# Folding a weight unit on four column groups of TensorE, then turning it with four transposes

## The chip, the cores and the metric

The kernel runs on one core of a Trainium2 chip. The metric is the device time of one execution in microseconds (us), the median of several runs. Engines are named as in the profile: PE is TensorE, DVE is VectorE, ACT is ScalarE, POOL is GpSimd, SP is SyncE, and PEld is the weight load of TensorE.

## The reference

Every input is small but one: 32 integer matrices of 1024 x 1024, 128 MiB in all. They are summed with 32 coefficients into a change of a linear layer's weight, the layer is applied to 2048 tokens of 1024 numbers, and the tokens are added to the result.

```python
dW = jnp.einsum('i,ijk->jk', scale * wscale, wq.astype(f32)) + jnp.dot(scale, wzp.astype(f32))
W = weight + dW                     # (1024, 1024)
db = jnp.einsum('i,ij->j', scale * bscale, bq.astype(f32)) + jnp.dot(scale, bzp.astype(f32))
b = bias + db
return x + jnp.einsum('bsi,oi->bso', x, W) + b     # x is (32, 64, 1024)
```

## The kernel before

**Units.** The 1024 rows of the weight are cut into 16 units (`UNITS`) of 64 rows (`H`). The 32 matrices are loaded four at a time, so a unit takes eight ring tiles (`NF = 8`) of 128 partitions x 2048 integers, 1 MiB each. In a tile partition 4c + a holds the pair of rows 2c, 2c + 1 of the unit from matrix group a. So after the eight tiles of a unit are added up in `W[:, u % 2]`, each row of the weight is still spread over four neighbouring partitions: the four groups have to be added up, which is done by a product with `fold`, a 128 x 32 matrix of ones and zeros.

**Queues and order.** Nothing is scheduled by a tool: each engine has a list written by hand and semaphores between them.

- SP issues the ring's loads (L131). There are five buffers (`RING`), and the load of tile t waits until DVE has taken tile t - 5 (`summed`). After the last of them it issues one large store of the output (L142), and then two small ones (L145).
- DVE has one instruction per tile (L212): W = ring tile x coefficient + W. The first of a unit also waits until the unit before the last has been turned (`w_turned`), since W has two halves.
- PE and ACT do the rest of a unit. `turn_w` (L251) waits for the unit's sum; it takes 16 blocks of W, 128 x 128 each, as the stationary operand, with `fold` as the moving one (32 columns): each product adds the four groups and turns the block at once. `take_w` on ACT (L315) copies the result into `WT` and adds the constant `zp_sum`. Then PE makes the unit's products (L276): two banks, for each eight k-blocks, and for each of these two products with 512 tokens, one on the column group of PE for output partitions 0 to 63 and one on that for 64 to 127. ACT takes a bank out and adds the bias (`take_product`, L321), PE turns it back by four transposes (`turn_back`, L259), and ACT copies it to `y` (`take_result`, L326; for the last unit DVE does, L218).

An fp32 product stands in the trace as two matmul records: the 32 products of a unit as 64 records, the 16 of `turn_w` as 32. A transpose is one record.

Of the kernel before, what the change touches and what calls it, by code (L numbers as in the profile page):

```python
# [20 lines left out]
def cond_linear_residual(nc: bass.Bass, x, scale, wq, wscale, bq, bscale, zp, weight, bias, out):  # L21
# [20 lines left out]
    with ctx:  # L42
# [7 lines left out]
        xT = sb("xT", [P, KT, TOK])  # L50
        W = sb("W", [P, 2, SLOT])
        stage = sb("stage", [P, SLOT])
        WT = sb("WT", [P, 2, KT, H])
        yT = sb("yT", [P, 2, BANK])
        y = sb("y", [P, TT, OUT])
# [15 lines left out]
        b_col = sb("b_col", [P, UNITS])  # L71

        acc = ctx.enter_context(nc.psum_tensor("acc", [P, Q, BANK], F32))
        turn = ctx.enter_context(nc.psum_tensor("turn", [P, 2, KT * P], F32))

        tile_loaded = [sem(f"tile_loaded{s}") for s in range(RING)]
        x_loaded = [sem(f"x_loaded{i}") for i in range(TT // X_TILE)]
# [14 lines left out]
        x_turned = sem("x_turned")  # L92
        xT_ready = sem("xT_ready")
        summed = sem("summed")
        w_turned = sem("w_turned")
        WT_ready = sem("WT_ready")
        bank_done = sem("bank_done")
# [7 lines left out]

        b_rows = W[0:N + 1, 1, 0:OUT]
        bq_rows = W[0:N, 1, OUT:2 * OUT].bitcast(I32)

        def y_bank(u, b):

# [58 lines left out]
        @block.vector  # L169
        def _(dve):  # L170
            dve.wait_ge(picked, F)
            nc.vector.reduce_sum(fold[:, :], pick[:, :, :].rearrange("p a c -> p c a"), axis=AX.X).then_inc(setup, 1)  # L172
            nc.vector.reduce_sum(group[:, :], pick[:, :, :], axis=AX.X).then_inc(setup, 1)
            dve.wait_ge(coefs_loaded, 3 * 16)
            nc.vector.tensor_tensor(coef[:, :], scale_all[:, :], wscale_all[:, :], ALU.mult).then_inc(setup, 1)  # L175
            nc.vector.tensor_tensor(zp_terms[:, :], scale_all[:, :], zp_all[:, :], ALU.mult).then_inc(setup, 1)
            dve.wait_ge(setup, 4)

            nc.vector.tensor_scalar(coef_f[:, :], coef[:, 0:NF], group[:, 0:1], None, ALU.mult).then_inc(coef_ready, 1)
            nc.vector.reduce_sum(zp_sum[:, :], zp_terms[:, :], axis=AX.X).then_inc(setup, 1)  # L180
            for a in range(1, F):
                dve.wait_ge(coef_ready, a)
                nc.vector.scalar_tensor_tensor(
                    out=coef_f[:, :], in0=coef[:, a * NF:(a + 1) * NF], scalar=group[:, a:a + 1], in1=coef_f[:, :],
                    op0=ALU.mult, op1=ALU.add).then_inc(coef_ready, 1)
            dve.wait_ge(coef_ready, F)

            def bias_rows():
                dve.wait_ge(bias_loaded, 5 * 16)
                nc.vector.memset(b_coef[N:N + 1, :], 1.0).then_inc(b_rows_ready, 1)  # L190
                nc.vector.tensor_copy(zp_colf[:, :], zp_col[:, :]).then_inc(setup, 1)  # L191
                dve.wait_ge(setup, 6)
                nc.vector.tensor_scalar(b_rows[0:N, :], bq_rows[:, :], bscale_col[:, 0:1], zp_colf[:, 0:1],  # L193
                                        ALU.mult, ALU.add).then_inc(b_rows_ready, 1)

            for t in range(UNITS * NF):
                u, i = t // NF, t % NF
                part = W[:, u % 2, :]
                if i == 0:
                    dve.wait_ge(resid_added, 2 * (u + 1))  # L200
                    if u == 1:

                        dve.wait_ge(b_done, 1)
                    if u >= 2:

                        dve.wait_ge(w_turned, u - 1)
                if t == RING - 1:
                    bias_rows()
                dve.wait_ge(tile_loaded[t % RING], 16 * (t // RING + 1))  # L209
                if i:  # L210
                    dve.wait_ge(summed, t)  # L211
                nc.vector.scalar_tensor_tensor(  # L212
                    out=part, in0=ring[:, t % RING, :], scalar=coef_f[:, i:i + 1],
                    in1=part if i else stage[:, :], op0=ALU.mult, op1=ALU.add).then_inc(summed, 1)

            for b in range(PAIRS):
                dve.wait_ge(y_turned, (UNITS - 1) * PAIRS + b + 1)
                nc.vector.tensor_copy(y_bank(UNITS - 1, b), as_bank(UNITS - 1, b)).then_inc(banks_free, 1)  # L218

        @block.tensor  # L220
        def _(pe):
            pe.wait_ge(ident_ready, 1)
            for t in range(TT):
                if t % X_TILE == 0:
                    pe.wait_ge(x_loaded[t // X_TILE], 16)
                if t >= 2:
                    pe.wait_ge(xT_ready, t - 1)
                for k in range(KT):
                    mm = nc.tensor.transpose(turn[:, t % 2, k * P:(k + 1) * P],  # L229
                                             y[:, t, k * P:(k + 1) * P], ident[:, :])  # L230
                mm.then_inc(x_turned, 1)

            pe.wait_ge(b_rows_ready, 2)
            for u in range(UNITS):

                for p0 in range(0, P, H):
                    mm = nc.tensor.matmul(acc[p0:p0 + H, 0, u:u + 1], b_rows[:, u * H:(u + 1) * H], b_coef[:, :],  # L237
                                          start=True, stop=True)
            mm.then_inc(b_done, 1)
            pe.wait_ge(xT_ready, TT)  # L240
            pe.wait_ge(setup, 1)

            def turn_w(u):

                pe.wait_ge(summed, (u + 1) * NF)
                if u >= 2:
                    pe.wait_ge(WT_ready, u - 1)
                for k in range(KT):
                    for r in range(2):
                        at = (2 * k + r) * G  # L250
                        mm = nc.tensor.matmul(turn[:, u % 2, at:at + G],  # L251
                                              W[:, u % 2, r * IN + k * P:r * IN + (k + 1) * P], fold[:, :],
                                              start=True, stop=True)
                mm.then_inc(w_turned, 1)

            def turn_back(u, b):
                pe.wait_ge(yT_ready, u * PAIRS + b + 1)
                for t in range(QT):
                    mm = nc.tensor.transpose(acc[:, bank(u, b), t * P:(t + 1) * P], yT[:, b, t * P:(t + 1) * P],  # L259
                                             ident[:, :])  # L260
                mm.then_inc(y_turned, 1)

            turn_w(0)
            pe.wait_ge(b_taken, 1)
            for u in range(UNITS):

                pe.wait_ge(WT_ready, u + 1)
                for b in range(PAIRS):
                    if u >= 2:
                        pe.wait_ge(banks_free, (u - 2) * PAIRS + b + 1)  # L270
                    for k in range(KT):
                        if u == UNITS - 1 and b == 1 and k == 2:
                            turn_back(u, 0)
                        for h in range(2):
                            at = (2 * b + h) * BANK
                            mm = nc.tensor.matmul(acc[h * H:(h + 1) * H, bank(u, b), :], WT[:, u % 2, k, :],  # L276
                                                  xT[:, k, at:at + BANK], start=(k == 0), stop=(k == KT - 1))
                    mm.then_inc(bank_done, 1)
                if u + 1 < UNITS:
                    turn_back(u, 0)  # L280
                    turn_w(u + 1)
                turn_back(u, 1)

        @block.scalar
        def _(act):
# [17 lines left out]
            for t in range(TT):  # L303
                act.wait_ge(x_turned, t + 1)
                nc.scalar.copy(xT[:, :, t * P:(t + 1) * P],  # L305
                               turn[:, t % 2, :].rearrange("k (j p) -> k j p", p=P)).then_inc(xT_ready, 1)
            act.wait_ge(b_done, 1)
            nc.scalar.copy(b_col[:, :], acc[:, 0, 0:UNITS]).then_inc(b_taken, 1)  # L308
            act.wait_ge(b_taken, 1)
            act.wait_ge(setup, 5)  # L310

            def take_w(u):

                act.wait_ge(w_turned, u + 1)
                nc.scalar.activation(WT[:, u % 2, :, :].rearrange("k j (c r) -> k j c r", r=2),  # L315
                                     turn[:, u % 2, 0:KT * H].rearrange("k (j r c) -> k j c r", r=2, c=G),
                                     ACT.Identity, bias=zp_sum[:, 0:1]).then_inc(WT_ready, 1)

            def take_product(u, b):
                act.wait_ge(bank_done, u * PAIRS + b + 1)  # L320
# [3 lines left out]
            def take_result(u, b):  # L324
                act.wait_ge(y_turned, u * PAIRS + b + 1)
                nc.scalar.copy(y_bank(u, b), as_bank(u, b)).then_inc(banks_free, 1)  # L326

            take_w(0)
            for u in range(UNITS):
                take_product(u, 0)  # L330
                take_product(u, 1)
                if u + 1 < UNITS:
                    take_result(u, 0)
                    take_w(u + 1)
                    take_result(u, 1)


# [25 lines left out]
```

## Time and profile before

| what | value |
|---|---|
| median of 3 runs | 389.85 us (389.16 to 390.18) |
| the profiled execution, its own time | 387.96 us |
| its span | 385.9 us |
| PE, DVE, ACT, POOL busy | 90%, 79%, 17%, 9% of the span |
| moved by DMA | 155.65 MB, 403 GB/s over the span |

The span is what the profile sees from the first to the last instruction; the execution's own time is 2.06 us longer. The three runs that were timed are 1.2 to 2.2 us longer than the profiled execution.

### The profile page before, as it was taken

Reading aid. Unit: us, or ns where it says so; the run is one execution under the profiler, and the core shown is the slowest. Engines: PE = TensorE matmul, PEld = TensorE weight load, DVE = VectorE, ACT = ScalarE, POOL = GpSimd, SP = SyncE. Lnnn points to the kernel's source line nnn. Section 1 sums busy time; section 2 is a strip of 40 time slices with the busy share of each in tenths; the row PEclk is TensorE's granted clock in tenths of the full one; section 3 lists DMA queues with packets and bytes.
Section 4 is the critical chain, followed back from the end, with each engine's and each line's share of the span. In section 5 each row is a group of like instructions: output and inputs, shape, how many; then the busy total and the mean of one; then the engine's idle time right before and its main releaser. Section 6 shows DMA issues by size and latency. Waiting matters only on the chain.

```text
span 385.9 us, 4348 instructions
## 1 busy us (share of the span) xinstructions
PE 347.3 (90%) x1856; PEld 171.3 (44%) x1856; DVE 305.1 (79%) x142; ACT 64.8 (17%) x96; POOL 33.0 (9%) x44
## 2 busy tenths in 40 slices
PE   0990379999999999999999999999999999999994
PEld 0970373445444353535353536353443535353531
DVE  0018998989999898989898988989998999899200
ACT  1681000111111110202020202011111112020200
POOL 3000002020100102020202020100202020200000
PEclk9996557999898989898989999898989898989899
DMA  7999999999999999999999999999999999999953
GB/s 255 428 393 420 421 419 422 421 419 422 423 419 421 419 423 421 420 422 420 420 419 423 421 422 419 423 423 418 422 419 423 420 422 421 419 424 417 416 222 109
DMA packets 24564, 155.65 MB, mean 403 GB/s; under 512 B 3009, under 2 KB 5057, under 8 KB 7138
## 3 DMA queue, kind: packets, MB, share of 16 engines
q1 hardware_dynamic: 23872, 154.94, 97.2%
q10 hardware_dynamic: 674, 0.45, 0.4%
q8 instruction: 14, 0.23, 0.2%
q14 instruction: 4, 0.03, 0.0%
HBM read 146.99 MB, written 8.39 MB: 403 GB/s over the span
## 4 chain that ended last, share of the span: by engine, by line
DMA 60%; DVE 25%; PE 10%; issue 1%; SPq 1%; ACT 1%; DVEq 0%
DMA ring<-_itok_Bx4096x_dram 60%; DVE W L212 25%; PE acc L276 8%; PE turn L251 2%; SPq L131 1%; SPq L125 0%; PE acc L259 0%; ACT WT L315 0%; ACT yT L321 0%; DVE y L218 0%; DVEq L209 0%; DVEq L211 0%; DVE zp_colf L191 0%; DVE b_coef L190 0%; DVE W L193 0%
## 5 line engine op out<-in xcount | busy, mean ns | idle before, releaser
L212 DVE SCALAR_TENSOR_TENSOR W<-ring,coef_f,W 128x2048 f32<-128x2048 int32 x112 | 263.4, 2352 | 24.0 <-DMA ring<-_itok_Bx4096x_dram 13.6
L276 PE MATMUL acc<-xT,WT 128*64 128x512 f32 x1024 | 246.5, 643 | 4.9 <-ACT WT L315 4.9
L276 PEld LDWEIGHTS acc<-xT,WT 128*64 128x64 f32 x1024 | 77.0, 149 | 163.7 <-issue 155.8
L251 PE MATMUL turn<-fold,W 128*128 128x32 f32 x512 | 62.7, 283 | 6.3 <-DVE W L212 6.2
L251 PEld LDWEIGHTS turn<-fold,W 128*128 128x128 f32 x512 | 61.9, 201 | 7.4 <-issue 6.3
L321 ACT ACTIVATE yT<-acc,b_col 128x512 f32<-128x512 f32 x32 | 22.0, 688 | 230.2 <-PE acc L276 230.2
L167 POOL TENSOR_TENSOR stage<-stage,pick 128x32 f32<-128x32 f32 x32 | 29.7, 949 | 300.0 <-DMA stage<-in_L_cond_weight_dram 300.0
L212 DVE SCALAR_TENSOR_TENSOR W<-ring,coef_f,stage 128x2048 f32<-128x2048 int32 x16 | 37.6, 2352 | 11.6 <-DMA ring<-_itok_Bx4096x_dram 11.6
L229 PE MATMUL turn<-ident,y 128*128 128x128 f32 x128 | 18.6, 307 | 11.0 <-DMA y<-in_x_dram 10.2
L259 PE MATMUL acc<-ident,yT 128*128 128x128 f32 x128 | 21.5, 292 | 0.8 <-ACT yT L321 0.8
L229 PEld LDWEIGHTS turn<-ident,y 128*128 128x128 f32 x128 | 16.5, 159 | 12.8 <-issue 10.5
L259 PEld LDWEIGHTS acc<-ident,yT 128*128 128x128 f32 x128 | 15.2, 154 | 14.7 <-issue 13.0
L315 ACT ACTIVATE WT<-turn,zp_sum 128x512 f32<-128x512 f32 x16 | 11.0, 687 | 58.2 <-PE turn L251 58.2
L218 DVE COPY y<-acc 128x512 f32<-128x512 f32 x2 | 1.4, 692 | 22.0 <-PE acc L259 22.0
L326 ACT COPY y<-acc 128x512 f32<-128x512 f32 x30 | 17.4, 579 | 0.3 <-PE acc L259 0.2
L305 ACT COPY xT<-turn 128x1024 f32<-128x1024 f32 x16 | 15.8, 1014 | 6.9 <-PE turn L229 6.8
L237 PE MATMUL acc<-b_coef,W 33*64 33x1 f32 x64 | 3.6, 243 | 11.3 <-DVE W L193 11.3
L175 DVE TENSOR_TENSOR coef<-scale_all,wscale_all 128x32 f32<-128x32 f32 x1 | 0.2, 191 | 15.4 <-DMA zp_all<-in__lenS_dram 15.4
L237 PEld LDWEIGHTS acc<-b_coef,W 33*64 33x64 f32 x64 | 3.5, 222 | 11.5 <-DVE W L193 11.5
L172 DVE TENSOR_REDUCE fold<-pick 128x32 f32<-128x128 f32 x1 | 0.4, 369 | 4.0 <-POOL pick L159 4.0
L308 ACT COPY b_col<-acc 128x16 f32<-128x16 f32 x1 | 0.2, 173 | 13.9 <-PE acc L237 13.9
L305 ACT ACT_TABLE_LOAD x1 | 1.3, 1283 | 6.6 <-issue 6.6
(17 smaller groups left out, 6.2 us busy)
## 6 DMA issues: line engine op xcount, KB each, us to landing
ring<-_itok_Bx4096x_dram SPq DMA_DIRECT2D x128, 1024.0 KB, 10.6
y<-in_x_dram SPq DMA_DIRECT2D x4, 2048.0 KB, 15.8
out_dram<-y SPq DMA_DIRECT2D x1, 7168.0 KB, 26.8
stage<-in_L_cond_weight_dram SPq DMA_DIRECT2D x15, 256.0 KB, 10.0
out_dram<-y SPq DMA_DIRECT2D x2, 512.0 KB, 3.2
stage<-in_L_cond_weight_dram ACTq DMA_DIRECT2D x1, 256.0 KB, 19.6
W<-in_itok_Bx_dram ACTq DMA_DIRECT2D x1, 128.0 KB
scale_all<-in_condB_scale_dram ACTq DMA_DIRECT2D x1, 16.0 KB, 9.1
```

The source lines that it names most:

```text
L131: sp.dma_start(ring[:, t % RING, :], wq[i:N:NF, u * H:(u + 1) * H, :].rearrange("a (c r) k -> c a (r k)", r=2)).then_inc(tile_loaded[t % R ...
L167: nc.gpsimd.tensor_tensor(diag, diag, pick[:, 0, :], ALU.add).then_inc(resid_added, 1)
L212: nc.vector.scalar_tensor_tensor(out=part, in0=ring[:, t % RING, :], scalar=coef_f[:, i:i + 1], in1=part if i else stage[:, :], op0=ALU.mu ...
L229: mm = nc.tensor.transpose(turn[:, t % 2, k * P:(k + 1) * P], y[:, t, k * P:(k + 1) * P], ident[:, :])
L237: mm = nc.tensor.matmul(acc[p0:p0 + H, 0, u:u + 1], b_rows[:, u * H:(u + 1) * H], b_coef[:, :], start=True, stop=True)
L251: mm = nc.tensor.matmul(turn[:, u % 2, at:at + G], W[:, u % 2, r * IN + k * P:r * IN + (k + 1) * P], fold[:, :], start=True, stop=True)
L259: mm = nc.tensor.transpose(acc[:, bank(u, b), t * P:(t + 1) * P], yT[:, b, t * P:(t + 1) * P], ident[:, :])
L276: mm = nc.tensor.matmul(acc[h * H:(h + 1) * H, bank(u, b), :], WT[:, u % 2, k, :], xT[:, k, at:at + BANK], start=(k == 0), stop=(k == KT - 1))
L305: nc.scalar.copy(xT[:, :, t * P:(t + 1) * P], turn[:, t % 2, :].rearrange("k (j p) -> k j p", p=P)).then_inc(xT_ready, 1)
L315: nc.scalar.activation(WT[:, u % 2, :, :].rearrange("k j (c r) -> k j c r", r=2), turn[:, u % 2, 0:KT * H].rearrange("k (j r c) -> k j c r ...
L321: nc.scalar.activation(yT[:, b, :], acc[:, bank(u, b), :], ACT.Identity, bias=b_col[:, u:u + 1]).then_inc(yT_ready, 1)
L326: nc.scalar.copy(y_bank(u, b), as_bank(u, b)).then_inc(banks_free, 1)
```

## The change

`turn_w` did two things at once, adding the groups and turning. The change parts them. `add_w` makes four products with `fold` as the stationary operand and W as the moving one, 512 columns each; product j writes output partitions 32j to 32j + 31 of one bank, so each has a column group of PE of its own. ACT copies that bank to `folded` (new, 128 x 512) and adds `zp_sum` there (`take_folded`). `turn_w` is now four transposes of 128 x 128, and `take_w` is a plain copy whose write is in steps of two elements, where its read was before.

```diff
-                for k in range(KT):
-                    for r in range(2):
-                        at = (2 * k + r) * G
-                        mm = nc.tensor.matmul(turn[:, u % 2, at:at + G],
-                                              W[:, u % 2, r * IN + k * P:r * IN + (k + 1) * P], fold[:, :],
-                                              start=True, stop=True)
-                mm.then_inc(w_turned, 1)
...
+            def add_w(u):
                 pe.wait_ge(summed, (u + 1) * NF)
                 if u >= 2:
+                    pe.wait_ge(w_folded, u - 1)
+                for j in range(4):
+                    rows = W[:, u % 2, j % 2 * IN:(j % 2 + 1) * IN].rearrange("p (m h k) -> p h m k", h=2, k=P)
+                    mm = nc.tensor.matmul(turn[j * G:(j + 1) * G, u % 2, :], fold[:, :], rows[:, j // 2, :, :],
+                                          start=True, stop=True)
+                mm.then_inc(w_added, 1)
+
+            def turn_w(u):
+                pe.wait_ge(w_folded, u + 1)
+                if u >= 2:
                     pe.wait_ge(WT_ready, u - 1)
+                for m in range(KT // 2):
+                    mm = nc.tensor.transpose(turn[:, 2 + u % 2, m * P:(m + 1) * P], folded[:, m * P:(m + 1) * P],
+                                             ident[:, :])
                 mm.then_inc(w_turned, 1)
...
                 if u + 1 < UNITS:
+
+                    add_w(u + 1)
                     turn_back(u, 0)
                     turn_w(u + 1)
                 turn_back(u, 1)
...
+            def take_folded(u):
+                act.wait_ge(w_added, u + 1)
+                if u:
+                    act.wait_ge(w_turned, u)
+                nc.scalar.activation(folded[:, :], turn[:, u % 2, :], ACT.Identity,
+                                     bias=zp_sum[:, 0:1]).then_inc(w_folded, 1)
+
             def take_w(u):
 
                 act.wait_ge(w_turned, u + 1)
-                nc.scalar.activation(WT[:, u % 2, :, :].rearrange("k j (c r) -> k j c r", r=2),
-                                     turn[:, u % 2, 0:KT * H].rearrange("k (j r c) -> k j c r", r=2, c=G),
-                                     ACT.Identity, bias=zp_sum[:, 0:1]).then_inc(WT_ready, 1)
+                nc.scalar.copy(WT[:, u % 2, :, :].rearrange("k j (c r) -> k j r c", r=2),
+                               turn[:, 2 + u % 2, :].rearrange("k (j r c) -> k j r c", r=2, c=G)).then_inc(WT_ready, 1)
...
                 if u + 1 < UNITS:
+                    take_folded(u + 1)
+                    take_w(u + 1)
                     take_result(u, 0)
-                    take_w(u + 1)
                     take_result(u, 1)
```

`turn` is declared as four banks instead of two pairs of banks, which is the same memory; the transposes of x at the start read and write it through `x_turn` as before. The first DVE instruction of a unit now waits for `w_added` in place of `w_turned`.

On PE, this is the piece between the products of two units, in the middle of the program, before the change (the last columns are the shape of the output and how many):

```order
L276 MATMUL acc<-xT,WT 64x512 x32
L259 MATMUL acc<-ident,yT 128x128 x4
L251 MATMUL turn<-fold,W 128x32 x16
L259 MATMUL acc<-ident,yT 128x128 x4
L276 MATMUL acc<-xT,WT 64x512 x32
```

and the same piece in the changed kernel:

```order
L292 MATMUL acc<-xT,WT 64x512 x32
L258 MATMUL turn<-W,fold 32x512 x4
L274 MATMUL acc<-ident,yT 128x128 x4
L267 MATMUL turn<-ident,folded 128x128 x4
L274 MATMUL acc<-ident,yT 128x128 x4
L292 MATMUL acc<-xT,WT 64x512 x32
```

The adding stands ahead of both groups of transposes that turn results back, and the first of these stands between the adding and the turning.

On ACT, between the copies of one unit's banks and of the next one's, before:

```order
L321 ACTIVATE yT<-acc,b_col 128x512 [waits bank_done] x2
L326 COPY y<-acc 128x4x2x64 [waits y_turned]
L315 ACTIVATE WT<-turn,zp_sum 128x512 [waits w_turned]
L326 COPY y<-acc 128x4x2x64 [waits y_turned]
```

and now:

```order
L345 ACTIVATE yT<-acc,b_col 128x512 [waits bank_done] x2
L334 ACTIVATE folded<-turn,zp_sum 128x512 [waits w_turned,w_added]
L340 COPY WT<-turn 128x8x2x32 [waits w_turned]
L350 COPY y<-acc 128x4x2x64 [waits y_turned] x2
```

Both copies of results moved behind the weight, and there is one instruction more.

## Rows read from the trace of the kernel before

**Rows 1.** The page: tenths of PE's granted clock, and GB/s, in 40 slices.
```profile
PEclk9996557999898989898989999898989898989899
GB/s 255 428 393 420 421 419 422 421 419 422 423 419 421 419 423 421 420 422 420 420 419 423 421 422 419 423 423 418 422 419 423 420 422 421 419 424 417 416 222 109
```

**Rows 2.** Waits: who waited for whom, us in total, times, longest.
```profile
DVE W L212 <- DMA ring<-_itok_Bx4096x_dram: 25.1, 36, 7.5
...
PE turn L251 <- DVE W L212: 6.2, 1, 6.2
```

**Rows 3.** Timeline of DVE: start, length, line, count, idle before.
```profile
71.05 2.35 DVE L212 SCALAR_TENSOR_TENSOR W<-ring,coef_f,stage 128x2048 f32<-128x2048 int32 x1 [0.23 <-DMA ring<-_itok_Bx4096x_dram]
...
339.30 2.35 DVE L212 SCALAR_TENSOR_TENSOR W<-ring,coef_f,stage 128x2048 f32<-128x2048 int32 x1 [0.23 <-DMA ring<-_itok_Bx4096x_dram]
341.76 17.14 DVE L212 SCALAR_TENSOR_TENSOR W<-ring,coef_f,W 128x2048 f32<-128x2048 int32 x7
```

**Rows 4.** Timeline of PE: the first two units, then behind the last but one.
```profile
50.65 7.00 PE L251 MATMUL turn<-fold,W 128*128 128x32 f32 x32 [6.20 <-DVE W L212]
58.61 16.22 PE L276 MATMUL acc<-xT,WT 128*64 128x512 f32 x64 [0.96 <-ACT WT L315]
...
79.69 13.95 PE L276 MATMUL acc<-xT,WT 128*64 128x512 f32 x64 [0.31 <-ACT WT L315]
...
358.95 0.66 PE L259 MATMUL acc<-ident,yT 128*128 128x128 f32 x4
```

**Rows 5.** The chain that ended last, from the last unit's sums: start, length.
```profile
336.72 2.36 DVE W L212
339.13 3.77 PE turn L251 x32
342.92 0.70 ACT WT L315
343.67 15.35 PE acc L276 x64
359.01 0.59 PE acc L259 x4
359.61 3.51 PE turn L251 x32
363.14 0.70 ACT WT L315
363.88 10.33 PE acc L276 x40
...
380.14 0.70 ACT yT L321
380.89 0.67 PE acc L259 x4
381.58 0.69 DVE y L218
```

**Rows 6.** Timeline, the start of the last unit's products.
```profile
363.72 0.58 ACT L326 COPY y<-acc 128x512 f32<-128x512 f32 x1
363.88 0.29 PEld L276 LDWEIGHTS acc<-xT,WT 128*64 128x64 f32 x4 [0.55 <-ACT WT L315]
363.88 1.12 PE L276 MATMUL acc<-xT,WT 128*64 128x512 f32 x2 [0.31 <-ACT WT L315]
```

**Rows 7.** Windows: busy us (x count) of PE, PEld, DVE, ACT, POOL; clock, DMA share, GB/s.
```profile
79.80:93.50 13.70, 13.70 (x64) 4.40 (x64) 11.81 (x6) 1.00 (x2) 2.01 (x2) 1.00 1.01 419
...
363.90:366.90 3.00, 3.00 (x8) 0.98 (x10) 0.00 (x0) 0.40 (x1) 0.00 (x0) 0.50 1.02 419
...
373.60:376.20 2.60, 2.60 (x16) 1.04 (x14) 0.69 (x1) 0.00 (x0) 0.00 (x0) 1.00 0.00 0
```

**Rows 8.** Timeline of SP's stores.
```profile
347.17 0.60 SPq L142 DMA_DIRECT2D out_dram<-y  x1
375.55 7.13 SPq L145 DMA_DIRECT2D out_dram<-y  x2
```

More of the change, by code:

```diff
@@ L52, in cond_linear_residual @@
         stage = sb("stage", [P, SLOT])
+        folded = sb("folded", [P, BANK])
         WT = sb("WT", [P, 2, KT, H])
@@ L73, in cond_linear_residual @@
         acc = ctx.enter_context(nc.psum_tensor("acc", [P, Q, BANK], F32))
-        turn = ctx.enter_context(nc.psum_tensor("turn", [P, 2, KT * P], F32))
+        turn = ctx.enter_context(nc.psum_tensor("turn", [P, 4, BANK], F32))
         tile_loaded = [sem(f"tile_loaded{s}") for s in range(RING)]
@@ L94, in cond_linear_residual @@
         summed = sem("summed")
+        w_added = sem("w_added")
+        w_folded = sem("w_folded")
         w_turned = sem("w_turned")
@@ L107, in cond_linear_residual, with x_turn @@
         bq_rows = W[0:N, 1, OUT:2 * OUT].bitcast(I32)
+        def x_turn(t):
+            return turn[:, t % 2 * 2:t % 2 * 2 + 2, :].rearrange("p s f -> p (s f)")
         def y_bank(u, b):
@@ L204, in _ @@
                     if u >= 2:
-                        dve.wait_ge(w_turned, u - 1)
+                        dve.wait_ge(w_added, u - 1)
                 if t == RING - 1:
@@ L228, in _ @@
                 for k in range(KT):
-                    mm = nc.tensor.transpose(turn[:, t % 2, k * P:(k + 1) * P],
+                    mm = nc.tensor.transpose(x_turn(t)[:, k * P:(k + 1) * P],
                                              y[:, t, k * P:(k + 1) * P], ident[:, :])
@@ L241, in _ @@
             pe.wait_ge(setup, 1)
-            def turn_w(u):
+            def add_w(u):
                 pe.wait_ge(summed, (u + 1) * NF)
                 if u >= 2:
-                    pe.wait_ge(WT_ready, u - 1)
-                for k in range(KT):
-                    for r in range(2):
-                        at = (2 * k + r) * G
-                        mm = nc.tensor.matmul(turn[:, u % 2, at:at + G],
-                                              W[:, u % 2, r * IN + k * P:r * IN + (k + 1) * P], fold[:, :],
-                                              start=True, stop=True)
+                    pe.wait_ge(w_folded, u - 1)
[7 more added lines that the diff above has]
+                if u >= 2:
+                    pe.wait_ge(WT_ready, u - 1)
+                for m in range(KT // 2):
+                    mm = nc.tensor.transpose(turn[:, 2 + u % 2, m * P:(m + 1) * P], folded[:, m * P:(m + 1) * P],
+                                             ident[:, :])
                 mm.then_inc(w_turned, 1)
@@ L261, in turn_back @@
                 mm.then_inc(y_turned, 1)
+            add_w(0)
             turn_w(0)
@@ L305, in _ @@
                 nc.scalar.copy(xT[:, :, t * P:(t + 1) * P],
-                               turn[:, t % 2, :].rearrange("k (j p) -> k j p", p=P)).then_inc(xT_ready, 1)
+                               x_turn(t).rearrange("k (j p) -> k j p", p=P)).then_inc(xT_ready, 1)
             act.wait_ge(b_done, 1)
@@ L326, in take_result @@
                 nc.scalar.copy(y_bank(u, b), as_bank(u, b)).then_inc(banks_free, 1)
+            take_folded(0)
             take_w(0)
```

## The prediction

> **What bounds the kernel now.** I read the 40 slices first. From the second slice to the 38th the DMA engines move some 420 GB/s, slice after slice [rows 1]: a flat line, which is what a kernel looks like that is held by its transfers. The waits agree: DVE waited 36 times for a ring tile, 25.1 us in all, and its first instruction of a unit came every 20.63 us, (339.30 - 71.05) / 13 [rows 2, 3]. PE looks like a bound too, at 90% busy, and only once was a wait of it for DVE's sum counted [rows 2]. But it follows. Unit 1's sum was there by 71.05 and its products began at 79.69, 8.6 us later; unit 14's sum was there at 339.08 and its products began at 343.67, 4.59 us later [rows 3, 4, 5]. So PE was behind early and has caught up: its unit takes less than 20.63 us, and from then on each unit starts when the sum is there. Nothing that PE does earlier in the middle can bring a tile sooner, since the ring's buffers are freed by DVE, and DVE's only wait for PE lies more than a unit back.
>
> What is left is the end. The last sum is ready at 341.76 + 17.14 = 358.90 [rows 3]. From there the chain is PE and ACT alone: turn, copy, products, copy, turn, copy [rows 5]. The last unit's products begin at 363.88, 4.98 us behind the sum. 0.5 us of that is lateness: PE was just done with unit 14's products and turned a bank back first, from 358.95 [rows 4].
>
> **The change part by part.** Of the fifteen units ahead of the last the cost counts only if PE falls behind; so I work out the last unit from 358.90, and then look whether PE keeps up.
>
> *The wait for the sum*: 0.05 us, from 339.08 to 339.13 [rows 5].
>
> *The adding*: four products with 32 output columns and 512 moving ones, in fp32. No row has such a product; the nearest have 64 output columns and two groups abreast. There 64 records took 13.70 us at the full clock, 0.214 each [rows 7], and they run in pairs: the first two of the last unit started together, four weight loads with them [rows 6]. So one record holds its group for 0.428 us, and a product for 0.856. 24 records took 5.33 us, which is 24 x 0.214 = 5.14 and 0.19 for the last to run out [rows 5]. Bounds: all four groups abreast 0.86 + 0.19 = 1.05 us; two by two 1.71 + 0.19 = 1.90; one after another 3.43 + 0.19 = 3.62. I take 1.05: two groups with different moving columns run side by side without loss, and the four here differ from them in nothing but number.
>
> *The Trainium skill, TensorE: Matmul & The Clock Gate, part 3, gives a measured 2.38 times for three column tiles with 32 columns and N = 512, not 3. By that, as an estimate, the four products would take 3.43 / 2.38 + 0.19 = 1.63 us and the sum would be 0.6 us later; no row here has more than two groups.*
>
> *folded and the four transposes*: an ACT copy of 128 x 512 with a bias, and four transposes from it with their hand-overs, are in the chain as they are: from 380.14 to 381.58, 1.44 us [rows 5], and 0.02 ahead of it. The turning back of unit 14's bank 0 stands between adding and transposes on PE; it takes 0.6 us while ACT copies for 0.7, so it is hidden. Without that cover it would cost 0.6.
>
> *WT*: a plain copy. The ACT copies of results take 0.58 us [rows 6] where the one with a bias takes 0.70 [rows 5]. Its write is in steps of two; between 0.58 and 0.70 I take 0.58, and 0.05 to the first product.
>
> Sum: 0.05 + 1.05 + 0.02 + 1.44 + 0.58 + 0.05 = 3.19 us. The last products begin at 362.09 and not at 363.88: **1.79 us earlier**. The lateness is gone as well, because products of unit 14 now end before the sum comes: 339.08 + 3.19 + 15.35 = 357.62 [rows 5].
>
> *Whether PE keeps up*: 3.19 + 15.35 = 18.54 us a unit against 20.63. It waits 2 us for each sum. PE would become the bound if the adding took over 20.63 - 15.35 - 2.14 = 3.14 us.
>
> *Moved on ACT*: both result copies go behind the weight's two. Who waits for them: PE's banks, a unit and more later, and the stores. The large store is issued at 347.17, behind the last ring load in SP's list [rows 8], while the copy that it needs, of unit 13's second bank, stands right behind the weight's copy of 342.92 [rows 5]; so it stays where it is. The small stores are ACT's no longer but DVE's, and come with the chain.
>
> *The stores*: DMA moved nothing from 373.60 to 376.20 [rows 7]: the large store is over, and the first small one, issued at about 375.5 [rows 8], can come 1.8 us sooner. The last follows the last copy. Nothing of the 1.8 us is lost there.
>
> *PE's clock*: the products of the last unit ran at a granted clock of 0.50, the lower of the levels 1.2 and 2.4 GHz, from 363.90 to 366.90 [rows 7]; that costs 1.5 us. Before it PE had worked on 32-column products for 3.5 us. In unit 1 the same turning came first and the products ran at 1.00 throughout, 13.95 us against 15.35 in unit 14 [rows 4, 5, 7]. So it isn't given. In the changed kernel PE idles for 1 to 3 us, adds densely for 0.9, and then does transposes and waits. Bounds: no fall in the products, 1.5 us gained; or a fall so early that adding and transposes are slow too. The same work at half the clock took 7.00 us in unit 0 and 3.77 in unit 14 [rows 4, 5]; the adding would take 0.9 more and the transposes about 0.3. I take it as it is now, since the pause between dense products is about as long: 4.5 us against 5.
>
> *The rule that speaks against the change is in the same page, part 4: a transpose in PE's transpose mode doesn't count as busy for the clock. By it the new pause holds 0.9 us of counted work where the old had 3.5 us of thin products, and the clock falls as now or earlier, never later. The fall behind the old pause [rows 7] fits with that but doesn't prove it, as there were few transposes in it; a sum by the rule would be that of the likeliest case, or that of the early fall.*
>
> Against its own time of 387.96 us the sum is 386.17. The median of the runs shown is 1.89 us above the profiled execution, and I carry that over: **389.85 - 1.79 = 388.06, say 388.1 us**. From no change this kernel can be told by about 0.3%, 1.2 us.
>
> **The rivals.**
> 1. *Four abreast, clock as now*: 388.1. Chance 0.42.
> 2. *Four abreast, and the clock stays up in the last products*: 1.79 + 1.5 = 3.3 us, 386.6. For it: the adding is denser than the turning was, and unit 1 shows that a fall isn't bound to come. Against: PE now idles ahead of the sum. 0.25.
> 3. *Four abreast, an early fall*: the adding and the transposes lose 1.2 of the 1.79 us: 389.3, within the uncertainty. 0.09.
> 4. *Two by two*: the adding takes 1.90, so 0.94 us are gained: 388.9; with the clock up, 387.4. For it: no row has more than two groups at once, and four moving streams of fp32 have to be read. 0.13, of it 0.04 with the clock up.
> 5. *The groups run one after another; slower.* 3.62 us of adding is over the 3.14 from which PE is the bound, and its unit then takes 2.14 + 3.62 + 15.35 = 21.11 us. Unit 0, at half the clock (8 x 0.86 + 0.26 = 7.1 us for the adding and some 2.3 for the rest) begins its products at 60.1, they end at 76.3, and the last unit's begin at 76.3 + 5.76 + 14 x 21.11 = 377.6 instead of 363.88: 13.7 us slower, 403.6. Against it: the pairs above. 0.05, and 0.03 for other losses of this kind that stay small, as a clock that is low for longer because PE now waits in each unit.
> 6. *The chain isn't shortened by anything*, because the last copies or stores wait for something else: 389.9. Only the large store could, and it is over by 373.60. 0.03.
>
> **How the numbers follow.** Faster by over 0.3%: cases 1 and 2 and the part of 4 with the clock up, 0.71. Within: 3, the rest of 4, and 6, 0.21. Slower: 0.08. The range reaches from case 2 with 0.4 us to spare, 386.2, over cases 1, 4 and 3 to 389.6; case 5 and part of 6 are left out.
>
> **What the profile after would show.** The adding as eight records within about 1.05 us, four starting at a time; 1.9 means two by two, 3.6 in series. Waits of PE for DVE's sum in nearly every unit, 1 to 3 us each, where now there is one. DVE's and DMA's rows as before, with the last sum at about 358.9. The last products 3.2 us behind it, with their own clock and length showing case 1, 2 or 3. I am wrong if the last sum itself moves, or if ACT's two copies in a row take more than 1.3 us, or if a unit of PE takes over 20.6 us.

## The result, and the profile after

| | before | after |
|---|---|---|
| median (range) | 389.50 us (389.07 to 390.18) | 385.85 us (384.57 to 385.93) |
| ratio | | 0.9896, 95% interval 0.9873 to 0.9918 |
| the profiled execution | 387.96 us | 384.57 us |
| its span | 385.9 us | 382.5 us |

The kernel is 3.65 us faster, 1.0%, where I had forecast 1.79 us. The time is under the range, by 0.35 us, and the gain twice as large as said.

The page of the changed kernel: busy time, then tenths of PE's granted clock and GB/s in 40 slices.

```profile
PE 309.5 (81%) x1536; PEld 125.1 (33%) x1536; DVE 305.1 (80%) x142; ACT 74.9 (20%) x112; POOL 33.1 (9%) x44
...
PEclk9997558999988999699969997999879898989999
...
GB/s 255 426 387 419 424 421 422 420 421 422 419 424 419 422 422 417 422 421 422 421 421 422 420 423 421 421 421 421 421 421 421 422 420 423 420 420 422 418 357 112
```

PE is 38 us less busy, and the transfers run on as in [rows 1]. The waits (who for whom, us in total, times, longest) show where PE's saved time went:

```profile
PE turn L258 <- DVE W L219: 40.8, 15, 6.2
DVE W L219 <- DMA ring<-_itok_Bx4096x_dram: 24.8, 34, 7.7
```

It is now a wait for the sum in 15 units, against one in [rows 2], and DVE's own wait for the ring has not changed. The middle of the kernel gave nothing, as forecast. What was gained lies behind the last sum. The chain that ended last, from there (start, length), to be laid beside [rows 5]:

```profile
356.37 2.36 DVE W L219
358.73 0.04 issue
358.78 1.11 PE turn L258 x8
359.89 0.02 issue
359.91 0.70 ACT folded L334
360.61 0.04 issue
360.65 0.67 PE turn L267 x4
361.32 0.02 issue
361.35 0.62 ACT WT L340
361.97 0.04 issue
362.01 8.80 PE acc L292 x40
370.82 0.59 PE acc L274 x4
371.40 5.33 PE acc L292 x24
376.73 0.02 issue
376.75 0.70 ACT yT L345
```

The last sum is there at 358.73 (358.90 before), the products begin at 362.01 (363.88) and are over at 376.73 (380.13, by one more line of the chain before):

```profile
374.80 5.33 PE acc L276 x24
```

So 1.87 us were gained up to the products, 0.17 of it because the sum itself came sooner, and 1.52 us within them: 40 records took 8.80 us where they took 10.33 [rows 5]. 1.87 + 1.52 = 3.39 us, which is the whole difference of the two profiled executions, 387.96 - 384.57. The windows of the changed kernel (as [rows 7]) say what the second part is:

```profile
94.90:108.50 13.60, 13.60 (x64) 4.32 (x62) 12.80 (x6) 1.42 (x3) 2.38 (x2) 1.00 1.01 420
111.97:113.90 1.93, 1.93 (x9) 0.27 (x10) 1.75 (x1) 0.00 (x0) 0.00 (x0) 0.50 0.99 412
...
362.10:370.70 8.60, 8.60 (x40) 2.68 (x40) 0.00 (x0) 1.51 (x3) 0.00 (x0) 1.00 1.01 412
```

The last products ran at 1.00, the level of 2.4 GHz, from the first; before, their first 3.0 us ran at 0.50. The clock still falls in eight of the fourteen units between the first and the last: in five so early that the adding is slow, as at 111.97, and in three just behind a fast adding, so that twelve transposes and the first products are slow, but there nobody waits for PE. Unit 14 is one of the three (timeline of PE: start, length, count, idle before):

```profile
338.92 1.07 PE L258 MATMUL turn<-W,fold 128*32 128x512 f32 x8 [2.45 <-DVE W L219]
...
342.69 14.25 PE L292 MATMUL acc<-xT,WT 128*64 128x512 f32 x64
```

So the dense adding alone doesn't hold the clock; PE had idled 2.45 us ahead of it, and 1.83 us ahead of the last unit's, where it stayed up.

### The profile page after: what moved, and what is told of

The parts are those of the page before. It is cut to its first block, busy times and chain, and to the rows that moved or that the text cites. A ratio compares the mean times of both kernels' runs of the same rounds, so it can differ in the third digit from the quotient of the medians.

```text
span 382.5 us, 3753 instructions
## 1 busy us (share of the span) xinstructions
PE 309.5 (81%) x1536; PEld 125.1 (33%) x1536; DVE 305.1 (80%) x142; ACT 74.9 (20%) x112; POOL 33.1 (9%) x44
## 4 chain that ended last, share of the span: by engine, by line
DMA 66%; DVE 26%; PE 4%; issue 1%; SPq 1%; ACT 1%; DVEq 0%
DMA ring<-_itok_Bx4096x_dram 66%; DVE W L219 25%; PE acc L292 4%; SPq L138 1%; SPq L132 1%; PE acc L274 0%; PE turn L258 0%; ACT yT L345 0%; ACT folded L334 0%; DVE y L225 0%; PE turn L267 0%; ACT WT L340 0%; DVEq L216 0%; DVEq L218 0%; DVE zp_colf L198 0%
## 5 line engine op out<-in xcount | busy, mean ns | idle before, releaser
L292 PE MATMUL acc<-xT,WT 128*64 128x512 f32 x1024 | 228.9, 605 | 2.7 <-ACT WT L340 2.7
L292 PEld LDWEIGHTS acc<-xT,WT 128*64 128x64 f32 x1024 | 73.4, 141 | 148.1 <-issue 141.9
L258 PE MATMUL turn<-W,fold 128*32 128x512 f32 x128 | 22.3, 776 | 40.8 <-DVE W L219 40.8
L274 PE MATMUL acc<-ident,yT 128*128 128x128 f32 x128 | 27.4, 354 | 0.8 <-ACT yT L345 0.8
L274 PEld LDWEIGHTS acc<-ident,yT 128*128 128x128 f32 x128 | 19.7, 182 | 19.2 <-issue 16.7
L334 ACT ACTIVATE folded<-turn,zp_sum 128x512 f32<-128x512 f32 x16 | 11.0, 687 | 52.9 <-PE turn L258 52.9
L258 PEld LDWEIGHTS turn<-W,fold 128*32 128x32 f32 x128 | 2.8, 120 | 54.0 <-DVE W L219 47.7
L267 PE MATMUL turn<-ident,folded 128*128 128x128 f32 x64 | 14.4, 366 | 2.4 <-ACT folded L334 2.4
L340 ACT COPY WT<-turn 128x512 f32<-128x512 f32 x16 | 10.0, 625 | 16.1 <-PE turn L267 16.1
L267 PEld LDWEIGHTS turn<-ident,folded 128*128 128x128 f32 x64 | 9.4, 184 | 7.1 <-ACT folded L334 7.1
## 6 DMA issues: line engine op xcount, KB each, us to landing
stage<-in_L_cond_weight_dram ACTq DMA_DIRECT2D x1, 256.0 KB, 19.7
```

The source lines that it names most:

```text
L258: mm = nc.tensor.matmul(turn[j * G:(j + 1) * G, u % 2, :], fold[:, :], rows[:, j // 2, :, :], start=True, stop=True)
L267: mm = nc.tensor.transpose(turn[:, 2 + u % 2, m * P:(m + 1) * P], folded[:, m * P:(m + 1) * P], ident[:, :])
L334: nc.scalar.activation(folded[:, :], turn[:, u % 2, :], ACT.Identity, bias=zp_sum[:, 0:1]).then_inc(w_folded, 1)
L340: nc.scalar.copy(WT[:, u % 2, :, :].rearrange("k j (c r) -> k j r c", r=2), turn[:, 2 + u % 2, :].rearrange("k (j r c) -> k j r c", r=2, c ...
```

## The experiments

Two theories share the ground. The *path theory* is the prediction's sum: the time is the last sum's arrival plus what stands behind it. The *clock theory* adds: thin work (products with 32 moving columns) lets PE's clock fall, dense work (products with 512) holds it up, and idling lets it fall. The first four kernels ran in common rounds, in which the kernel before took 389.52 us (388.04 to 390.95, 23 runs).

**Order only (e1).** From the kernel before:

```diff
-                    turn_back(u, 0)
                     turn_w(u + 1)
+                    turn_back(u, 0)
                 turn_back(u, 1)
...
-                    take_result(u, 0)
                     take_w(u + 1)
+                    take_result(u, 0)
                     take_result(u, 1)
```

> The kernel before with only the order changed: the unit's turning stands ahead of both groups that turn results back, on PE and on ACT. Path theory (the last unit's products begin as soon as sum, turning and copy allow): they began 4.98 us behind the last sum, 0.54 of it lateness; the new order should take some 0.5 us off, about 389.0 against 389.5. Clock theory (the thin 32-column turning is what lets PE's clock fall for the first 3 us of the products): nothing changes in the turning, so the clock still falls in nearly every unit and in the last, and no more than 0.5 us is gained. Rival (the fall is a matter of when the unit begins, not of what PE did): the last products may run at the full clock, then 2.0 us faster.

Measured: 388.26 us, ratio 0.997 (0.9948 to 0.9992). The gain was 1.3 us, more than the 0.5 expected, but its profile shows no earlier start. The timeline of that kernel at the last unit (start, length, count, idle before):

```profile
359.38 3.76 PE L251 MATMUL turn<-fold,W 128*128 128x32 f32 x32
...
362.98 1.69 PE L259 MATMUL acc<-ident,yT 128*128 128x128 f32 x8
363.18 0.69 ACT L315 ACTIVATE WT<-turn,zp_sum 128x512 f32<-128x512 f32 x1 [2.99 <-PE turn L251]
...
364.60 9.81 PE L276 MATMUL acc<-xT,WT 128*64 128x512 f32 x40
```

The products begin at 364.60, later than the 363.88 of [rows 5], since eight transposes now stand between turning and products and the clock fell over them; 40 records then take 9.81 us. That execution's own time was 388.18 us, the kernel before's 387.96. So the 0.5 us isn't shown. Nor is it shown where the median's 1.3 us came from: it is more than either theory allowed. By the medians the order alone is worth about a third of the change's 3.65 us, and by the interval between 0.3 and 2.0 us.

**The last unit in the old way (e2).** From the changed kernel: unit 15 alone is added and turned by the sixteen thin products, between the two groups that turn back.

```diff
-                    add_w(u + 1)
-                    turn_back(u, 0)
-                    turn_w(u + 1)
+                    if new(u + 1):           # u + 1 < UNITS - 1
+                        add_w(u + 1)
+                        turn_back(u, 0)
+                        turn_w(u + 1)
+                    else:
+                        turn_back(u, 0)
+                        old_turn_w(u + 1)
```

> The changed kernel, but the last unit is added and turned in the old way, by sixteen thin products, between the two groups that turn back; units 0 to 14 are as changed. Path theory: PE is free when the last sum comes, so the old way begins at once; products some 4.5 to 5.0 us behind the sum, 0 to 0.5 us gained against the kernel before. Clock theory: the thin turning brings the fall back in the last unit, low for about 3 us of its products, so 389.0 to 389.5 in all. Rival (chance of timing, or PE's idle time in the units before): the clock stays up in the last unit and 1.5 us of the gain stay, about 387.5.

Measured: 388.95 us (387.51 to 390.69), ratio 0.9985 (0.9962 to 1.0008). With the last unit undone nothing measurable is left of the gain, though fifteen units of sixteen are in the new way. Its timeline:

```profile
358.67 6.83 PE L281 MATMUL turn<-fold,W 128*128 128x32 f32 x32 [2.07 <-DVE W L222]
...
366.34 10.19 PE L310 MATMUL acc<-xT,WT 128*64 128x512 f32 x40
```

In this execution (390.27 us) the fall came even earlier than the theory had it: PE had idled 2.07 us, and the turning itself ran at half the clock, 6.83 us.

**The last unit alone in the new way (e3).** The same edit the other way round, `new(u)` true for unit 15 alone.

> The kernel before, but the last unit is added and turned in the new way; units 0 to 14 are as before. Path theory: products of the last unit begin 3.3 to 3.5 us behind its sum (PE is just done with unit 14), 1.5 us sooner than before. Clock theory: the last products run at the full clock as well, 3.0 us gained in all, 386.5; the units before keep their fall. Rival (the gain of the clock comes from the idle time that PE has in every unit): the clock falls in the last unit as before and the gain is 1.5 us, 388.0.

Measured: 385.86 us (384.82 to 386.80), ratio 0.9907 (0.9874 to 0.9941), 0.6 us under the 386.5 of the clock theory. One unit of sixteen carries the gain. Windows of this kernel, unit 14's products and then the last's:

```profile
343.76:346.30 2.54, 2.54 (x7) 0.76 (x8) 2.44 (x2) 0.59 (x1) 0.00 (x0) 0.50 1.01 419
...
362.40:371.00 8.60, 8.60 (x40) 2.69 (x40) 0.00 (x0) 1.52 (x3) 0.00 (x0) 1.00 0.99 404
```

Behind the thin turning the clock is at 0.50, behind the dense adding at 1.00, in one execution. The order around it differs too, between these two units, but the order alone (e1) left the last products at half the clock.

**Filling PE's wait (e4).** From the changed kernel, behind a unit's products and ahead of `add_w`:

```diff
+FILL = 2
...
+            def fill(u):
+                if u:
+                    pe.wait_ge(banks_free, (u - 1) * PAIRS + 1)
+                for i in range(FILL):
+                    for h in range(2):
+                        nc.tensor.matmul(acc[h * H:(h + 1) * H, bank(u + 1, 0), :], WT[:, u % 2, i, :],
+                                         xT[:, i, h * BANK:(h + 1) * BANK], start=True, stop=True)
...
                 if u + 1 < UNITS:
-
+                    fill(u)
                     add_w(u + 1)
```

> The changed kernel with four extra products of 512 columns on PE between each unit's products and its wait for the next sum (1.7 us at the full clock, into a bank that is free and overwritten later; the output stays the same). Clock theory (the falls that are left in the changed kernel come from PE idling 1.3 to 4.5 us ahead of the sum): the falls become rare, mean clock over 0.93 against 0.904, and the time is that of the changed kernel, 385.9, within 0.3, since its last unit was at the full clock already. Rival (the falls are bound to the transposes and the waits between copies): as many falls as in the changed kernel, mean clock about 0.90.

Measured: 384.73 us, all six runs between 384.63 and 384.82, ratio 0.9876 (0.9848 to 0.9903). The clock is up as expected: its mean is 0.956 to 0.963, and in the profile it falls in one of the fourteen units between the first and the last, where it fell in eight. The time is 1.1 us under the changed kernel's 385.85 of other rounds, where I had expected none, and near its profiled execution's 384.57. Whether the filling makes this difference isn't shown, as the two kernels didn't share rounds. PE's wait for the sum went from 40.8 to 26.3 us:

```profile
PE turn L259 <- DVE W L220: 26.3, 14, 6.2
```

The next four kernels ran in common rounds with the kernel before at 390.01 us (387.95 to 391.21, 18 runs).

**The changed kernel again (e5).**

> The changed kernel once more, on the chip and in the rounds of the next three. Clock theory: its runs are spread by where a fall of PE's clock meets the last unit, between 384.6 (none, as with the filling) and about 387; median 385.8. Rival (the spread is noise of the transfers): the runs lie as close as those with the filling did, 0.2 us.

Measured: 384.69 us; four runs between 384.55 and 384.80 and one of 386.05, ratio 0.9882 (0.985 to 0.9913). The expected median, 385.8, was missed by 1.1 us: without any filling the changed kernel is as fast here as the filled one was in its own rounds. The spread is on the upper side only, and all of it is one run. A fall of the clock in the last unit would do that, and the 386.05 had the lowest mean clock, 0.898 against 0.909 to 0.943; but one run can't tell it from other noise. In the profiled execution the clock fell in ten of the fourteen units between the first and the last, and not in the last.

**Two column groups at a time (e6).**

```diff
-                    mm = nc.tensor.matmul(turn[j * G:(j + 1) * G, u % 2, :], fold[:, :], rows[:, j // 2, :, :],
+                    mm = nc.tensor.matmul(turn[j % 2 * G:(j % 2 + 1) * G, u % 2, :], fold[:, :], rows[:, j // 2, :, :],
```

> The changed kernel with products j = 0, 2 on output partitions 0 to 31 and j = 1, 3 on 32 to 63, so that only two column groups work at a time; two of the four sums are overwritten and the output isn't the reference's. Path theory: the adding takes 1.9 us instead of 1.06, all else as before, so the time is 0.85 us over the changed kernel's, 386.7. Rival (concurrency of the groups is worth nothing, the adding is short for another reason): no difference.

**One column group (e7).** The same line with `turn[0:G, u % 2, :]`.

> The changed kernel with all four products on output partitions 0 to 31, one after another; three of the four sums are overwritten and the output isn't the reference's. Path theory: the adding takes 3.6 us, 2.55 over the changed kernel. If the clock stays up as it now mostly does, PE's unit is 3.6 + 2.2 + 13.95 = 19.8 us, still under 20.6, so the time is 385.8 + 2.55 = 388.4. Rival, as predicted at first: with products of 15.35 us PE's unit is 21.1 us, PE becomes the bound and the time is 13 to 18 us over the changed kernel's.

Measured: 385.52 us (385.38 to 385.65) and 387.19 us (386.97 to 387.47), ratios 0.9896 (0.9867 to 0.9925) and 0.9933 (0.9911 to 0.9955). Over the changed kernel of these rounds that is 0.83 and 2.50 us, as the path theory says (0.85 and 2.55). The absolute numbers, 386.7 and 388.4, were 1.2 us too high, since they were reckoned from a changed kernel of 385.8. The adding of the last unit, by the timelines of the two kernels:

```profile
358.78 1.91 PE L258 MATMUL turn<-W,fold 128*32 128x512 f32 x8 [1.82 <-DVE W L219]
```
```profile
358.82 3.62 PE L258 MATMUL turn<-W,fold 128*32 128x512 f32 x8
...
364.58 8.80 PE L292 MATMUL acc<-xT,WT 128*64 128x512 f32 x40 [0.26 <-ACT WT L340]
```

So four groups abreast take 1.07 us, two 1.91, one 3.62, and all three lengths had been worked out before from pairs [rows 5, 6]. And with one group PE was not the bound: its unit takes 19.7 us at the full clock and it waited for the sum still. Its timeline in the middle:

```profile
97.32 13.95 PE L292 MATMUL acc<-xT,WT 128*64 128x512 f32 x64 [0.27 <-ACT WT L340]
111.91 3.62 PE L258 MATMUL turn<-W,fold 128*32 128x512 f32 x8 [0.64 <-DVE W L219]
```

This kernel also bears on the clock. Its pause between the products of two units is longer than that of the kernel before (5.9 us ahead of the last products against 4.9), but 3.62 us of it are dense, and the products behind it ran at the full clock in all sixteen units: 13.95 us, and 8.80 for the last 40 records.

**The last unit in the old way, with PE filled (e8).** The edits of e2 and e4 together.

> Units 0 to 14 as changed, the last unit added and turned in the old way, and the extra products of e4 ahead of every wait for a sum, the last too, so that PE idles no more than about 1 us before the thin turning. Clock theory (thin turning by itself lets the clock fall in the products behind it): products 4.5 us behind the sum and low for 1 to 3 us, 387 to 388. Rival (it is idling ahead of the turning that does it): the clock stays up, products 4.5 us behind the sum at the full clock, 385.9, as the adding is 1.2 to 1.3 us slower than the new one.

Measured: 387.58 us (387.11 to 388.98), ratio 0.9956 (0.9934 to 0.9979). The profiled execution took 388.93, as four of the eleven runs did within 0.05 us. Windows of it: the filling, the thin turning in two parts, the first products.

```profile
355.96:358.90 2.94, 2.47 (x14) 0.85 (x10) 2.81 (x2) 1.12 (x2) 0.00 (x0) 1.00 1.02 418
358.93:361.40 2.47, 2.47 (x22) 2.47 (x23) 0.00 (x0) 0.12 (x1) 0.00 (x0) 1.00 1.03 421
361.60:363.40 1.80, 1.80 (x10) 1.80 (x11) 0.00 (x0) 0.00 (x0) 0.00 (x0) 0.50 1.02 418
364.51:368.30 3.79, 3.79 (x11) 1.24 (x12) 0.00 (x0) 0.59 (x1) 0.00 (x0) 0.50 1.03 416
```

PE was busy 2.47 of the 2.94 us before the turning, and all through it, and the clock fell in the middle of the turning. So the thin products let it fall without a wait of more than half a microsecond: the clock theory's 387 to 388 us, not the rival's 385.9. None of the eleven runs came below 387.11, while none of the twelve with the filling and the dense adding (e4, e9) took more than 384.93; the path theory gives only 1.2 to 1.3 us of this difference. That its pause is longer (6.7 us from the end of the filling to the first product) isn't the cause by itself, since e7's of 5.9 us kept the clock and the 4.9 us of the kernel before lost it.

The last three kernels shared rounds with the kernel before at 389.09 us (387.74 to 391.19, 14 runs).

**The filled kernel again (e9).**

> The kernel of e4 once more, to stand beside e10 in the same rounds: 384.7, all runs within 0.3 us of each other.

Measured: 384.82 us (384.66 to 384.93), ratio 0.9888 (0.9863 to 0.9914).

**The last bank in two halves (e10).** From the filled kernel; the second half goes to a bank of unit 14, which is free by then.

```diff
+                        for s in range(2):
+                            for k in range(KT):
+                                if s == 0 and k == 4:
+                                    turn_back(u, 0)
+                                if s == 1 and k == 4:
+                                    half_back(0)
+                                for h in range(2):
+                                    at = (2 * b + h) * BANK + s * 2 * P
+                                    mm = nc.tensor.matmul(acc[h * H:(h + 1) * H, half_bank(s), 0:2 * P],
+                                                          WT[:, u % 2, k, :], xT[:, k, at:at + 2 * P],
+                                                          start=(k == 0), stop=(k == KT - 1))
+                            mm.then_inc(bank_done, 1)
+                        half_back(1)
```

ACT's bias copy, DVE's copy and the stores are halved with it; the very last store is issued by ACT, beside one of SP.

> The kernel of e4, and the last unit's second bank made in two halves of 256 columns in two PSUM banks, each with its own bias copy, turning back, copy to y and store, so that behind the last product only half of each is left. Behind the last product the changed kernel has 0.69 + 0.65 + 0.69 us of work and 0.15 of hand-overs; with half the columns I expect 0.4 + 0.45 + 0.4, about 0.8 us less, so 383.9. Rival (the weight loads of the shorter products, twice as many, cost as much as that): no change, 384.7.

Measured: 383.73 us (383.67 to 383.91), ratio 0.9862 (0.983 to 0.9894), 1.09 us under the filled kernel of these rounds. It is the fastest of all. The end of its chain:

```profile
371.58 3.60 PE acc L327 x32
375.18 0.37 PE acc L297 x2
375.55 1.90 PE acc L327 x16
377.45 0.02 issue
377.48 0.48 ACT yT L403
377.96 0.04 issue
378.00 0.45 PE acc L297 x2
378.46 0.02 issue
378.48 0.42 DVE y L237
```

Each step is as short as expected (0.48, 0.45, 0.42). But the products end later, at 377.45: the turning back of the first half stands among them, 0.37 us, and the shorter products cost 0.2 more. The last copy is over at 378.90, in the filled kernel at 379.01 (e4) and 378.98 (e9). So the expected time came by another way: most of the gain is in the stores, from the last copy to the end of the span 2.7 us against 3.6. The edit made the last stores smaller and gave one of them to ACT; which of the two did it isn't separated.

**PE idle ahead of the last sum (e11).** From the changed kernel:

```diff
-                    for k in range(KT):
+                    ks = 1 if u == UNITS - 2 and b == 1 else KT
+                    for k in range(ks):
```

> The changed kernel with the products of unit 14's second bank for k = 1 to 7 left out, so that PE idles some 8 us ahead of the last sum; the output isn't the reference's in those columns. Clock theory: the clock has fallen when the sum comes, the adding takes 1.9 us and the transposes longer too, and the first of the last unit's products run at half the clock: 1.2 to 2.9 us over the changed kernel without a fall, 385.9 to 387.6. Rival (an idle PE keeps its clock; only thin work lets it fall): 384.6, as without a fall.

Measured: 386.78 us (385.99 to 387.05), ratio 0.9932 (0.9911 to 0.9954). Its timeline at the last sum:

```profile
358.81 1.94 PE L258 MATMUL turn<-W,fold 128*32 128x512 f32 x8 [8.65 <-DVE W L219]
...
363.46 9.52 PE L293 MATMUL acc<-xT,WT 128*64 128x512 f32 x40
```

After 8.65 us of waiting the adding takes 1.94 us and not 1.07, the products begin 1.45 us later than in the changed kernel and lose another 0.7. This is the mechanism of rival 3 of the prediction, an early fall. It costs 2.2 us between the two profiled executions (386.73 and 384.57): 1.45 ahead of the products, where the rival had reckoned 1.2, and 0.7 in them.

## Why the prediction was wrong, step by step

- **What bounds the kernel**: right. The last sum came at 358.73 instead of 358.90, and fifteen units in the new way gave nothing measurable by themselves (388.95 us), while the last alone gave all (385.86). Only PE's waits came out longer than the 1 to 3 us foreseen: up to 4.5 us in the middle (ahead of the adding at 277.45), which costs nothing there by itself.
- **The adding**: right. 1.05 us worked out, 1.07 in the timeline and 1.11 in the chain. "Four groups abreast" was chosen over two (1.90, measured 1.91) and one (3.62, measured 3.62). The estimate from the Trainium skill (TensorE: Matmul & The Clock Gate, part 3) took its 2.38 times for three column tiles over to four and gave 1.63 us. Four groups are 3.62 / 1.07 = 3.4 times as fast as one here, so the measurement decides; no run has three.
- **From sum to products**: 3.19 us worked out, 3.28 measured; the plain copy takes 0.62 instead of 0.58. The 1.79 us became 1.87, with 0.17 of it from the earlier sum.
- **PE's clock: this is the step that failed.** "I take it as it is now, since the pause between dense products is about as long." The length of the pause was the wrong thing to look at. What PE does in it counts: thin turning lets the clock fall though PE hardly waits (e8, and units 2 to 15 of the kernel before), and with dense adding in the same place it stayed up in the last unit (e3, e4, e9, and e7 with the longer pause). Without the filling the dense adding isn't always enough, as the changed kernel's unit 14 shows, and after a wait of 8.65 us the clock is down (e11). The term was put at 0 and measured 1.52 us; the case had been given 0.25. The row that said so was at hand: unit 1's products at 13.95 us showed that it could stay up, and I used it for the doubt only.
- **The step to the median** failed too. I carried over 1.89 us from the profiled execution to the median of the kernel before. After the change the distance was 1.28 us, and with PE filled 0.04 (384.69 to 384.73). 0.35 of the 0.61 us is the kernel before itself: with a fourth run its median was 389.50, so its own distance was 1.54. That the rest of such distances is the clock is likely but not shown: in the rounds beside the experiments the kernel before's runs over 390.3 us have a mean clock of 0.892 or 0.893, the shorter ones 0.896 or 0.897; but among those shorter ones, from 387.74 to 390.24 us, the mean clock hardly differs. So of the 2.2 us by which the number missed, 1.5 are the clock in the last products and 0.6 this offset, and 0.1 the path. In the rounds of e5 the changed kernel's median was within 0.14 us of its fastest run, and there the gain was 5.3 us, 390.01 - 384.69.
- **The rule on transposes** of the Trainium skill (TensorE: Matmul & The Clock Gate, part 4), by which a transpose doesn't count as busy for the clock, so that it would fall as now or earlier, is not borne out in the last unit of the profiled execution, where it didn't fall with twelve transposes and 1.07 us of adding in the pause. In eight other units, with the same work in the pause, it fell. Nothing here settles the rule, since no run had transposes alone.
- **Rival 5, one group after another**, was priced at 403.6 us. The kernel that does this took 387.19. Its products were reckoned at 15.35 us, which is the length behind thin turning; behind dense adding they take 13.95 and PE isn't the bound. It is the same mistake once more. So the one rival of the other sign had no ground under it.
- **The stores**: right. The small ones followed the chain, the large one stayed.

What stays open: why the order alone took 1.3 us off the median; in which of the changed kernel's runs the clock fell in the last unit, which a mean clock can't tell; and whether the filling makes the changed kernel faster or only keeps its runs together.

## What to carry to other kernels

Where transfers set the pace, price a change by what stands behind the last of them, and try it on the last unit alone: one unit of sixteen gave 385.86 us and all of them 385.85. A term for PE's clock belongs in such a sum: look at the granted clock of the first products behind every stretch of thin products or idling, and price the case that the stretch becomes dense. And when the timed runs spread by more than the profile explains, ask whether the clock does it: with a few extra dense products in PE's waits every run of e4 and e9 was within 0.3 us of the best, where the changed kernel without them spread over 1.5.

## What the runs showed of the hardware

Column groups of 32 cost next to nothing in each other's company: eight fp32 records of 512 columns take 1.07 us on four groups, 1.91 on two, 3.62 on one. PE's granted clock fell to 0.50 in the midst of 4.74 us of products with 32 moving columns though PE was busy without a break, and stayed at 1.00 over a pause of 5.9 us that held 3.62 us of 512-column products. With 1.07 us of them in a pause of 5 us it stayed up in the last unit and fell in unit 14 of the same execution. Extra work cost no time: with 60 products of no use to the output all twelve runs took 384.6 to 384.9 us, where the changed kernel without them took 384.6 to 386.1.
